# Weight parts of the next layer: split at the layer boundary, or made a piece per step, parked in DRAM and loaded back

**Trace summary.** The page is one execution under the profiler, slowest core; times in us unless marked ns, Lnnn a source line. Parts: engine busy times, 40 slices in busy tenths (PEclk is TensorE's granted clock), DMA queues, the critical chain, the costliest instruction groups (busy, mean ns, idle before and its releaser), DMA issues.

```text
span 2904.3 us, 106555 instructions
## 1 busy us (share of the span) xinstructions
PE 2803.0 (97%) x38735; PEld 2284.4 (79%) x38735; DVE 2644.7 (91%) x3955; ACT 2307.3 (79%) x4230; POOL 2361.8 (81%) x2207
## 2 busy tenths in 40 slices
PE   7889999999999999999999999999999999999998
PEld 3668888788888878888878888878888877888886
DVE  5589999999999999999999999989999999999995
ACT  3467888878888878888788888878888888888885
POOL 2678888888888888888888888888888888888883
PEclk8799999999999999999999999999999999999999
DMA  4000000000000000000000000000000000000001
GB/s 134 24 2 2 0 0 0 0 14 27 1 0 0 0 14 27 1 0 0 0 2 21 20 0 0 0 1 14 27 1 0 0 1 14 5 1 0 0 0 30
DMA packets 21369, 27.88 MB, mean 10 GB/s; under 512 B 4896, under 2 KB 18208, under 8 KB 20384
## 3 DMA queue, kind: packets, MB, share of 16 engines
q1 hardware_dynamic: 21152, 24.99, 2.7%
HBM read 22.89 MB, written 2.10 MB: 9 GB/s over the span
## 4 chain that ended last, share of the span: by engine, by line
PE 88%; issue 4%; DVE 4%; ACT 2%; POOL 2%; POOLq 0%; DVEq 0%; ACTq 0%
PE o L808 11%; PE s L764 7%; PE o L795 7%; PE o L747 6%; PE p L747 5%; PE s L777 5%; PE p L837 5%; PE p L673 5%; PE p L674 4%; PE p L675 4%; PE p L850 4%; PE s L837 3%; PE o L673 2%; PE o L674 2%; PE o L675 2%
## 5 line engine op out<-in xcount | busy, mean ns | idle before, releaser
L444 POOL TENSOR_TENSOR arena<-arena 128x512 f32<-128x512 f32 x768 | 974.8, 1286 | 56.5 <-POOL xs_lo L432 43.6
L453 POOL TENSOR_TENSOR arena<-arena,rinv 128x512 f32<-128x512 f32 x768 | 777.8, 1044 | 188.9 <-DVE rinv L1532 188.9
L1467 DVE TENSOR_REDUCE ss<-sq 128x8 f32<-128x512 f32 x768 | 498.5, 669 | 0.5 <-ACT sq L1094 0.5
L462 POOL TENSOR_TENSOR es<-es,sinv 128x1024 f32<-128x1024 f32 x192 | 365.2, 1902 | 115.3 <-DVE sinv L1573 108.0
L1122 ACT ACTIVATE es<-es 128x1024 f32<-128x1024 f32 x192 | 203.5, 1060 | 247.5 <-DVE es L1556 242.3
L808 PE MATMUL o<-oT,wo_s 128*128 128x256 f32 x1536 | 357.1, 385 | 0.0
L1480 DVE TENSOR_TENSOR arena<-p,tabs 128x1024 f32<-128x1024 f32 x288 | 350.2, 1216 | 7.1 <-ACT sq L1094 6.1
L1480 DVE TENSOR_TENSOR arena<-o,tabs 128x1024 f32<-128x1024 f32 x288 | 350.5, 1217 | 2.8 <-ACT sq L1094 2.2
L808 PEld LDWEIGHTS o<-oT,wo_s 128*128 128x128 f32 x1536 | 284.0, 190 | 41.2
L1547 DVE TENSOR_REDUCE smax<-s 128x16 f32<-128x1024 f32 x192 | 229.5, 1196 | 75.1 <-PE s L764 75.0
L673 PE MATMUL p<-w_hi,xs_hi 128*128 128x512 f32 x576 | 289.5, 503 | 1.8 <-ACT vt L1103 1.0
(11 more groups left out here) (235 smaller groups left out, 6809.0 us busy)
## 6 DMA issues: line engine op xcount, KB each, us to landing
w_raw<-in_wqkv SPq DMA_DIRECT2D x6, 1536.0 KB, 6.9
wo_s<-in_wo SPq DMA_DIRECT2D x6, 512.0 KB, 3.7
out_x<-xtok SPq DMA_DIRECT2D x8, 256.0 KB, 2.5
w_raw<-in_w SPq DMA_DIRECT2D x6, 341.0 KB, 4.0
xtok<-in_x SPq DMA_DIRECT2D x3, 512.0 KB, 7.1
arena<-in_ctx SPq DMA_DIRECT2D x3, 512.0 KB, 7.2
w_s<-in_w SPq DMA_DIRECT2D x6, 192.0 KB, 3.5
oT<-in_w SPq DMA_DIRECT2D x3, 341.0 KB, 5.6
```

The source lines that it names most:

```text
L444: gps.tensor_tensor(total, cosine, sine[:, :, ::-1, :], ALU.add).then_inc(add_done, 1)
L453: gps.tensor_tensor(g3(ad[:, c, :], DH), g3(ad[:, c, :], DH), bc(rinv[:, 8 * c:8 * c + 8], DH), ALU.mult).then_inc(rv_done, 1)
L462: gps.tensor_tensor(g3(es[:, a, :], S), g3(es[:, a, :], S), bc(sinv[:, a, :], S), ALU.mult).then_inc(pn_ready, 1)
L1467: v.tensor_reduce(ss[:, 8 * c:8 * c + 8], g3(sq[:, u, :], DH), AX_X, ALU.add).then_inc(ss_red, 1)
```

**Timings so far.**

- median of 3 runs: 2908.06 us
- the profiled execution, its span: 2906.13 us, 2904.3 us
- busy: PE, DVE, ACT, POOL: 97%, 91%, 79%, 81%
- `w_hi` piece on ACT (line 1071), 36 of them: 0.626 us median
- `w_lo` piece on POOL (line 419), 36 of them: 1.277 us median
- landing of a 512 KB load (`wo_s`) and of the 1536 KB one (`w_raw`): 3.7 us, 6.9 us

**Task.**

```python
for i in range(6):                       # DEPTH
    x = attn_layer(shift_tokens(x), Wqkv[i], q_scale[i], k_scale[i], Wo[i]) + x
    x = ffn_layer(shift_tokens(x), ln_g[i], ln_b[i], W1[i], b1[i], W2[i], b2[i]) + x

def attn_layer(x, Wqkv, qs, ksc, Wo):
    q, k, v = jnp.split(x @ Wqkv, 3, -1)     # Wqkv: 128 x 3072, float32
    ...                                      # norm, rotary, windowed attention
    return out @ Wo
```

**Change tried.** Layer 0 is split as before. For layers 1 to 5 the parts are made one layer ahead: in steps 4 to 9 of layer L, one piece per step, ACT copies a piece of the next layer's `w_raw` to `w_cut`, POOL subtracts in place in `w_raw`, and SyncE writes both (256 KB each) to a DRAM tensor. At the end of the layer SyncE loads each piece into `w_hi` and `w_lo` as soon as PE has used that piece for the last time. PE waits for the loads. To place the cuts, ACT and POOL have ten steps written out in each layer, where they had six and three, and the last layer stands outside their outer loop. PE and DVE keep their loops. The table of scales holds half as much and is broadcast.

```diff
+            def put_parts(L):
+                for i in range(6):
+                    sl = slice(WCOL[i], WCOL[i] + 512)
+                    sp.wait_ge(hi_cut, 6 * L + i + 1)
+                    if L > 0:
+                        sp.wait_ge(w_in[i], 32 * L)
+                    sp.dma_start(w_parts[0, i], w_cut[:].bitcast(F32)).then_inc(hi_put, 16)
+                    sp.wait_ge(lo_cut, 6 * L + i + 1)
+                    sp.dma_start(w_parts[1, i], w_raw[:, sl]).then_inc(lo_put, 16)
...
+            def get_parts(L):
+                for u in range(6):
+                    sl = slice(WCOL[u], WCOL[u] + 512)
+                    sp.wait_ge(qkv_mm, 6 * NTILE * L + 6 * NTILE - 5 + u)
+                    sp.dma_start(w_hi[:, sl].bitcast(F32), w_parts[0, u]).then_inc(w_in[u], 16)
+                    sp.dma_start(w_lo[:, sl].bitcast(F32), w_parts[1, u]).then_inc(w_in[u], 16)
...
+            for L in range(DEPTH - 1):
+                put_parts(L)
+                if L < DEPTH - 2:
+                    sp.dma_start(w_raw[:], wqkv[L + 2]).then_inc(ld_wqkv, 16)
+                get_parts(L)
+                next_layer(L)
...
 # POOL
+            def cut_lo_at(q, L, cut):
+                if cut and FIRST_CUT <= q < FIRST_CUT + 6:
+                    i = q - FIRST_CUT
+                    sl = slice(WCOL[i], WCOL[i] + 512)
+                    pool.wait_ge(hi_cut, 6 * L + i + 1)
+                    gps.tensor_tensor(w_raw[:, sl], w_raw[:, sl], w_cut[:].bitcast(F32), ALU.subtract).then_inc(lo_cut, 1)
...
-                split_lo_at(q, 2, L, 3)
                 rotary_sum(k - 2, 1, 2)
-                split_lo_at(q, 2, L, 2)
...
                 rotary_sum(k - 1, 1, 0)
-                split_lo_at(q, 1, L, 0)
+                cut_lo_at(q, L, cut)
                 normalise(k - 2, 1)
                 rotary_sum(k - 1, 1, 1)
-                split_lo_at(q, 1, L, 1)
...
+            with pool.Fori(1, DEPTH - 1) as L:
+                for q in range(10):
+                    step(NQUAD * L + q, q, L, True)
+                with pool.Fori(10, NQUAD) as q:
+                    step(NQUAD * L + q, q, L)
...
 # PE, project()
                 if a == 0 and first:
-                    pe.wait_ge(whi_done, 6 * L + u + 1)
-                    pe.wait_ge(wlo_done, 6 * L + u + 1)
+                    if isinstance(L, int):
+                        pe.wait_ge(whi_done, u + 1)
+                        pe.wait_ge(wlo_done, u + 1)
+                    else:
+                        pe.wait_ge(w_in[u], 32 * L)
...
 # ACT
+            def cut_hi_at(q, L, cut):
+                if cut and FIRST_CUT <= q < FIRST_CUT + 6:
+                    i = q - FIRST_CUT
+                    sl = slice(WCOL[i], WCOL[i] + 512)
+                    if i == 0:
+                        act.wait_ge(ld_wqkv, 16 * L + 32)
+                    if i > 0 or not isinstance(L, int):
+                        act.wait_ge(hi_put, 96 * L + 16 * i)
+                        act.wait_ge(lo_cut, 6 * L + i)
+                    nc.scalar.copy(w_cut[:], w_raw[:, sl]).then_inc(hi_cut, 1)
...
                 stationary_hi(k - 1, 0, local(q, 1), settled)
                 ffn_rstd(k - 5)
+                cut_hi_at(q, L, cut)
                 exponent(k - 3, 1)
...
+            with act.Fori(1, DEPTH - 1) as L:
+                for q in range(10):
+                    step(NQUAD * L + q, q, L, True)
+                with act.Fori(10, NQUAD) as q:
+                    step(NQUAD * L + q, q, L)
```

More of the change, by code:

```diff
@@ L35 @@
 NEWTON = 9
+FIRST_CUT = 4
 PAIRS = DEPTH * NQUAD
@@ L110, in transformer_program @@
         rot_base = sb("rot_base", [128, 4 * DH])
-        scales = sb("scales", [128, DEPTH, 4, DH])
+        scales = sb("scales", [128, DEPTH, 2, DH])
         tabs = sb("tabs", [128, 4 * DH])
@@ L122, in transformer_program @@
         w_lo = sb("w_lo", [128, 3 * INNER], F32R)
+        w_cut = sb("w_cut", [128, 512], F32R)
+        w_parts = nc.dram_tensor("w_parts", (2, 6, 128, 512), F32, kind="Internal").ap()
         wo_s = sb("wo_s", [128, 8, 128])
@@ L230, in transformer_program @@
         wlo_done, tabs_ready, vec_ready = sem("wlo_done"), sem("tabs_ready"), sem("vec_ready")
+        hi_cut, lo_cut, hi_put, lo_put = sem("hi_cut"), sem("lo_cut"), sem("hi_put"), sem("lo_put")
+        w_in = [sem(f"w_in{u}") for u in range(6)]
         ld_bias, bias_mm, gain_ready, w1_ready = sem("ld_bias"), sem("bias_mm"), sem("gain_ready"), sem("w1_ready")
@@ L243, in mid, with four @@
             return ap.unsqueeze(1).broadcast_to([ap.shape[0], n, ap.shape[1]])
+        def four(t):
+            return t[:].rearrange("p (k v n) -> p k v n", k=2, v=2)
         def g3(ap, n):
@@ L296, in chained @@
         def chained(L):
-            return not isinstance(L, int) or L == DEPTH
+            return not isinstance(L, int) or L > 0
         def free(eng, users):
@@ L331, in _ @@
                 rep = src.partition_broadcast(128)
-                sp.dma_start(scales[:, :, 2 * k, :], rep).then_inc(ld_tab, 16)
-                sp.dma_start(scales[:, :, 2 * k + 1, :], rep).then_inc(ld_tab, 16)
+                sp.dma_start(scales[:, :, k, :], rep).then_inc(ld_tab, 16)
             sp.dma_start(w_raw[:], wqkv[0]).then_inc(ld_wqkv, 16)
@@ L336, in _ @@
             sp.dma_start(w2_s[:], w2[0]).then_inc(ld_w2, 16)
[L337 to L341, removed]
+            def put_parts(L):
[7 more added lines that the diff above has]
+                    sp.dma_start(w_parts[1, i], w_raw[:, sl]).then_inc(lo_put, 16)
+                sp.wait_ge(hi_put, 96 * L + 96)
+                sp.wait_ge(lo_put, 96 * L + 96)
@@ L343, in _, with next_layer @@
+            def get_parts(L):
[4 more added lines that the diff above has]
+                    sp.dma_start(w_lo[:, sl].bitcast(F32), w_parts[1, u]).then_inc(w_in[u], 16)
+            def next_layer(L):
                 sp.wait_ge(wo_mm, NQUAD * L + NQUAD)
-                sp.dma_start(wo_s[:], wo[bass.ds(L + 1, 1)].rearrange("o p k n -> (o p) k n")).then_inc(ld_wo, 16)
+                sp.dma_start(wo_s[:], wo[L + 1]).then_inc(ld_wo, 16)
@@ L346, in _ @@
                 sp.wait_ge(vec_ready, L + 1)
                 sp.wait_ge(w1_ready, L + 1)
-                sp.dma_start(w1_raw[:], w1[bass.ds(L + 1, 1)].rearrange("o p n -> (o p) n")).then_inc(ld_w1, 16)
+                sp.dma_start(w1_raw[:], w1[L + 1]).then_inc(ld_w1, 16)
                 sp.wait_ge(w2_mm, NQUAD * L + NQUAD)
-                sp.dma_start(w2_s[:], w2[bass.ds(L + 1, 1)].rearrange("o p k n -> (o p) k n")).then_inc(ld_w2, 16)
+                sp.dma_start(w2_s[:], w2[L + 1]).then_inc(ld_w2, 16)
@@ L351, in _ @@
+            sp.wait_ge(whi_done, 6)
+            sp.wait_ge(wlo_done, 6)
+            sp.dma_start(w_raw[:], wqkv[1]).then_inc(ld_wqkv, 16)
+            for L in range(DEPTH - 1):
[4 more added lines that the diff above has]
+                next_layer(L)
             ov = out.rearrange("(p t) d -> t p d", t=TOK)
@@ L413, in normalise_x1, with split_lo @@
                                   ALU.mult).then_inc(y_normed, 1)
-            def split_lo(L, i):
-                pool.wait_ge(whi_done, 6 * L + i + 1)
+            def split_lo(i):
+                pool.wait_ge(whi_done, i + 1)
                 sl = slice(WCOL[i], WCOL[i] + 512)
@@ L463, in normalise, with step @@
                                   ALU.mult).then_inc(pn_ready, 1)
[L465 to L470, removed]
+            def cut_lo_at(q, L, cut):
[4 more added lines that the diff above has]
+                    gps.tensor_tensor(w_raw[:, sl], w_raw[:, sl], w_cut[:].bitcast(F32), ALU.subtract).then_inc(lo_cut, 1)
+            def step(k, q, L, cut=False):
                 stationary_lo(k - 1, 0, local(q, 1))
-                split_lo_at(q, 2, L, 3)
                 rotary_sum(k - 2, 1, 2)
-                split_lo_at(q, 2, L, 2)
                 scale_qk(k - 2, 0, 0)
                 scale_qk(k - 2, 0, 1)
-                split_lo_at(q, 2, L, 4)
                 scale_qk(k - 2, 0, 2)
@@ L482, in step @@
                 scale_qk(k - 2, 1, 1)
-                split_lo_at(q, 2, L, 5)
                 rotary_sum(k - 2, 1, 3)
@@ L509, in _ @@
                 if i < 6:
-                    split_lo(0, i)
+                    split_lo(i)
                 if i in (6, 7):
@@ L516, in _ @@
                 rotary_sum(0, 0, u, hoisted=True)
+            for q in range(10):
+                step(q, q, 0, True)
+            with pool.Fori(10, NQUAD) as q:
+                step(q, q, 0)
+            with pool.Fori(1, DEPTH - 1) as L:
+                for q in range(10):
+                    step(NQUAD * L + q, q, L, True)
+                with pool.Fori(10, NQUAD) as q:
+                    step(NQUAD * L + q, q, L)
             for q in range(3):
-                step(q, q, 0)
+                step(NQUAD * (DEPTH - 1) + q, q, DEPTH - 1)
             with pool.Fori(3, NQUAD) as q:
[L520 to L525, removed]
```

(28 more changed lines are left out.)

**Predicted.** TensorE (PE) was taken to bound the kernel at 28.0 to 28.2 us a step. From 2908.1 us, 3.3 at the first boundary and 1.1 for ACT's loop turn were subtracted: 2903.7 us, range 2894 to 2911.

**After the run.** The edit cost 3.1% of the run time.

The changed kernel takes 2996.78 us (median of 4 runs, 2993.62 to 3004.44) against 2908.37 us before (median of 4 runs): a ratio of 1.0307, with a 95% interval of 1.0286 to 1.0328. It is 3.1% slower. The profiled execution spans 2991.8 us, against 2904.3 us before.

A forecast was written before the change was run, and what follows sets the result against it.

The forecast's parts named there:

- the cuts go in front of waits of 2.6 us (POOL) and 1.7 us (ACT), so they cost nothing: Thirty cuts, each 1.28 us on POOL and 0.63 on ACT, placed before operations already waiting for DVE: no cost.
- Without the splits 3.3 us go at the first boundary: First boundary step, 31.9 us: splits delay DVE's rotary product and PE; 3.3 of the 3.9 us excess goes.
- Nothing at the other four boundaries: Other four boundary steps, 33.5 to 34.3 us: splits hide under PE's own 3.7 us gap at its loop's turn; gain 0.
- ACT's lost turn of its loop is worth 1.1 us: Step 14, layers 1 to 4: ACT's 2.3 us issue precedes an extra 1.1 us; one loop turn fewer saves 1.1 us.
- PE won't wait for the loads of the parts: Loads at layer end: some 15 us between a piece's last and next use, 512 KB lands in 3.7 us; no wait.
- The way to slower that was named: Four boundaries and thirty cut steps: loads during PE's code fetch plus cut costs, some 2919 us; slower by over 0.2%: 0.18.
- The other half of that way: In the thirty steps with cuts: each cut costs 0.2 us, part of the 14 to 18 us loss in the slower case.

**Why the prediction was wrong.**

The prediction was 2903.7 us, 4.4 us faster, with a range of 2894 to 2911 us. The changed kernel took 2996.78 us, 88 us slower.

**The cause.** ACT's copy of a weight piece into the one buffer `w_cut` waits for POOL's subtraction of the piece in front to have read it. The copy stands near the start of ACT's step, the subtraction near the end of POOL's, and on the clock these two places adjoin: POOL's end of one step runs while ACT starts the next. ACT stood 6 us in 21 copies and 9.5 us in four, 162 us in all, with the exponent and the copy of pT, which PE needs, behind it. That made the steps in which the copy waits about 30.9 us long instead of 27 to 28, and the steps with cuts took 94.8 us more in the trace. Giving the rounded piece a second buffer, and changing nothing else, brought 2899.08 us, 9 to 10 us under the kernel before. Moving the copy four operations down in ACT's order, with the single buffer kept, brought 2913.42 us.

**The step that failed: the cuts go in front of waits of 2.6 us (POOL) and 1.7 us (ACT), so they cost nothing.** The work was judged rightly: 1.28 us on POOL and 0.6 us on ACT, thirty times, hide fully once the buffer is doubled. The waits of the copy itself were left out. The diff shows them (`act.wait_ge(lo_cut, 6 * L + i)` and the one on `hi_put`), and the prediction puts them at nothing without giving a reason; they measured 162 us of ACT's time. By the step numbers 28 us lie between two cuts. They do, for one engine. Between ACT's piece i and POOL's piece i-1 there is nothing: a step's number is a label, and each engine runs it at another time. ACT was ready to copy layer 2's third piece at 1199.05 us, and POOL's subtraction of the second ran until 1205.12.

**Missed with it: SyncE's order.** The copy also waits for the buffer's write to DRAM. In layers 1 to 4 SyncE sends the first write only after the load of w2, which waits for the last FFN product of the layer in front. That added 3.6 us in the fourth step of each, and the longer stop of PE (5.8 us in layer 2) was followed by 3.7 us of work at a granted clock of 0.50. With that write sent first, the step fell from some 35.8 to 32.15 us, and the kernel by 8.2 us. The prediction has neither the wait nor the clock.

**Without the splits 3.3 us go at the first boundary: right in size, its working in part.** That step fell from 31.93 to 28.61 us, in the changed kernel and when the splits are left out of the kernel before. Small DVE operations had taken 1.2 us each instead of 0.23, three in a row. The prediction puts all three down to the subtractions; the lines of the kernel before, behind the first of them, show the second beside a rotary sum:

```profile
573.45 1.27 POOL L444 TENSOR_TENSOR arena<-arena 128x512 f32<-128x512 f32 x1
573.60 1.20 DVE L1525 SCALAR_TENSOR_TENSOR nwt<-nwt 128x64 f32<-128x64 f32 x1
574.68 1.27 POOL L419 TENSOR_TENSOR w_lo<-w_raw,w_hi 128x512 fp32r<-128x512 f32 x1
574.84 1.20 DVE L1527 TENSOR_TENSOR nwt<-nwt 128x64 f32<-128x64 f32 x1
```

Without the splits one such operation is slow at this boundary, beside a rotary sum. DVE's rotary product slips by 2.4 to 2.5 us against the steps in front, where the prediction says 2.9; its sum does not use that number. The Trainium skill, in "SBUF — State Buffer", section "Who interferes with whom", says that a DVE instruction with two SBUF inputs contends with a GpSimd instruction that reads SBUF, that the lock is exclusive, and that the order of issue decides who is blocked. The trace agrees: each of the three DVE operations starts within 0.25 us behind a POOL operation (at 572.17, 573.45 and 574.68) and ends some 0.1 us behind its end.

**Nothing at the other four boundaries: right for the splits.** Leaving the splits out of the kernel before took 1.0 us off the four steps together. In the changed kernel they grew by 2.9 us. PE's standstill of 3.7 us there is its own: it remains, at 3.66 to 4.20 us, with no split anywhere. The Trainium skill, in "Runtime: NRT & Kernel Launch", section "Instruction fetch mechanics", says that a taken branch to code outside the engine's window must wait for a DMA fetch of it. The trace agrees in place: the standstill comes at the four turns of PE's outer loop and not at the first boundary, where PE falls through into the loop. That it is such a fetch is not tested by a run.

**ACT's lost turn of its loop is worth 1.1 us: right.** Step 14 of layer 4 fell from 29.18 to 27.99 us, and with the splits left out but the loop kept it stayed at 29.05.

**PE won't wait for the loads of the parts: right.** In the changed kernel the loads of piece 0 were issued 20 us before PE's first product of the layer and took some 3 us.

**The way to slower that was named, loads that lengthen PE's standstill by 2 to 3 us at four boundaries:** real, and too small by far to be the cause. The standstill grew to 4.65 to 5.67 us in the changed kernel. Without the loads, on the kernel with two buffers, it fell back to 3.76 to 4.12 us, the four boundary steps by 4.2 us and the time by 5.5 us. PE's code also lost its waits for the loads there, so the layout of the code is not shut out as a part of it. The other half of that way, 0.2 us for each cut, is not there: steps 3 to 8 of layers 1 to 4 take 671.2 us with two buffers and all the cuts, and 670.7 us in the kernel that has no split work at all.

**Not foreseen: steps without any cut are 0.2 us shorter.** They went from 28.17 to 27.98 us in every kernel in which PE's waits at a layer's start were changed, the one with the splits left out among them. In the kernel before PE shows 0.4 us of issue at each turn of its inner loop in layers 1 to 5, none in layer 0, and none that long in the other kernels. The change leaves PE's inner loop as it is; only the waits in the first step, in front of it, differ. That the place of the loop in the code does this is only argued, and no run tested it. Summed over layers 1 to 5 it is worth some 5 to 7 us, which is more than the moved splits themselves bring at the boundaries. It is of the size to explain why the kernel with two buffers, which has all that the prediction counted and not the waits, came out 4.6 us below the 2903.7 us forecast.

**What to carry to other kernels.**

Before work is put in a free slot, list every wait it brings, and for each put the waiting operation and its releaser on the clock of the trace, not on the step numbers of the source: two places one step apart by the numbers in the code can adjoin in time. A single buffer between two engines whose steps are offset turns their orders into one; a second buffer of 2 KB per partition was worth 98 us here, and a later place in ACT's order 83. In an in-order engine the price of a wait is what stands behind it, not what stands in front.

**What the runs showed of the hardware.**

- Thirty writes of 256 KB pairs to DRAM and their loads, 31 MB more than before, cost the compute engines no visible time in the steps: with two buffers steps 3 to 8 of layers 1 to 4 took 671.2 us, and 670.7 us in the kernel without any split work. The one cost seen was on PE's standstill at its loop's turn, 4.43 to 5.17 us with 3 MB of loads around it and 3.76 to 4.12 without (and without PE's waits for them).
- A 256 KB write of the buffer landed in 2.0 us (median) in the changed kernel and in 3.3 us with two buffers; a 256 KB load in 2.9 to 3.5 us, six pairs issued within 15 us.
- At each turn of PE's outer loop the granted clock fell to its lower level for a while. In the kernel before, PE stood still from 1483.43 to 1487.14 us; the clock was 1.00 (2.4 GHz) until 1488.2, 0.50 (1.2 GHz) from 1488.4 to 1491.6, and 1.00 again from 1492. The matmuls of the low stretch took 0.63 us where 0.39 is usual. In 23 of the 28 turns in these seven traces the clock was already low at the first matmul, which took 0.79 us; in five it was not, and the matmul took 0.49. The low clock was there at once behind a standstill of 3.66 us and came later behind one of 4.07, so the length of the standstill alone doesn't decide when it comes.
